# Expert layers: gate and up projections from fp32 to three fp32r products, row gathers one expert earlier, table rows in a ring of eight

## The edit

Gate and up are computed as three fp32r products of high and low parts: high times high, high times low, low times high. ScalarE makes the high parts of the weights and of the turned rows, VectorE the low parts by subtraction. The normalisation moves from VectorE to ScalarE, as a scale and a bias, and so the table holds minus mean times reciprocal deviation. Weights of gate and up may be loaded anew once they are split. The split weights have one buffer in the first expert stage and two in the second. XN, the turned rows and guT go from two buffers to one. The rows are gathered up to five experts ahead, the rows of the table lie in a ring of eight, and a loop pass has eight experts. The first expert stage ends with its semaphores cleared and a barrier.

```diff
-                experts(nc, x_rows, tab1, x1, ring, ..., slot_token, "a")
+                experts(nc, x_rows, tab1, x1, ring, ..., slot_token, "a", 1)
...
-            experts(nc, x2, tab2, out_rows, ring, ..., slot_token, "b")
+            experts(nc, x2, tab2, out_rows, ring, ..., slot_token, "b", 2, last=True)
...
+    PASS = 2 * RING
+    AHEAD = RING + 1
...
-        tab = [sb(f"tab{k}", [P, E + 2], F32) for k in range(RING)]
+        tab = [sb(f"tab{k}", [P, E + 2], F32) for k in range(PASS)]
...
-        XN = [sb(f"xn{k}", [P, D], F32) for k in range(2)]
-        XT = [sb(f"xt{k}", [P, KD, P], F32) for k in range(2)]
+        XN = sb("xn", [P, D], F32)
+        xt_hi = sb("xt_hi", [P, KD, P], F32R)
+        xt_lo = sb("xt_lo", [P, KD, P], F32R)
+        W_hi, W_lo = ([sb(f"w_{name}{k}", [P, 2 * GU], F32R) for k in range(SPLIT)] for name in ("hi", "lo"))
...
     def _(sp):
-                for part, done in enumerate((gate_done, up_done, down_done)):
+                for part, done in enumerate((*w_made, down_done)):
                     sp.wait_ge(done, e - RING + 1)
-                    ring.load(sp, e, k, part)
+                    ring.load(sp, e, k % RING, part)
...
     def _(pool):
             def body(i, k, e):
                 pool.tensor_copy(stored[k][:, :], slot_token[:, bass.ds(e, 1)]).then_inc(stored_made, 1)
-                if not beyond(e + RING - 1):
-                    fetch(e + RING - 1, (k + RING - 1) % RING)
+                if known(e) and e == 0:
+                    fetch(e + RING, k + RING)
+                if not beyond(e + AHEAD):
+                    fetch(e + AHEAD, (k + AHEAD) % PASS)
...
     def _(dve):
-            def norm(i, e, k):
-                ...
+            def low_w(e, k, part):
+                at = columns(part)
+                dve.wait_ge(w_hi_made[part], e + 1)
+                dve.tensor_tensor(W_lo[k % SPLIT][:, at], W[k % RING][:, at], W_hi[k % SPLIT][:, at],
+                                  ALU.subtract)\
+                   .then_inc(w_made[part], 1)
+
+            def low_xt(e):
+                dve.wait_ge(xt_hi_made, e + 1)
+                dve.tensor_tensor(xt_lo[...], x_ps[:, :], xt_hi[...], ALU.subtract).then_inc(xt_made, 1)
...
             def body(i, k, e):
                 if not beyond(e + 2):
-                    norm(i + (k + 2) // RING, e + 2, (k + 2) % RING)
+                    low_w(e + 2, k + 2, 0)
+                    low_xt(e + 2)
                 if not beyond(e + 1):
                     mul(e + 1, k + 1)
+                if not beyond(e + 2):
+                    low_w(e + 2, k + 2, 1)
                 dve.wait_ge(down_done, e + 1)
                 wait(dve, added, (e - 1) * 16)
                 dve.tensor_scalar(result[k % 2][:, :], down_ps[k % 2][:, :],
...
     def _(act):
+            def norm(i, e, k):
+                act.wait_ge(rows_in[k % RING], 16 * rounds(i, k))
+                act.wait_ge(tab_in[k % PASS], i * 16 + (k // PASS) * 16 + 16)
+                wait(act, x_turned, e)
+                tab_k = tab[k % PASS]
+                act.activation(XN[:, :], XG[k % RING][:, :], ACT.Identity, bias=tab_k[:, E:E + 1],
+                               scale=tab_k[:, E + 1:E + 2]).then_inc(xn_made, 1)
+
+            def high_w(i, e, k, part):
+                at = columns(part)
+                act.wait_ge(ring.landed[part][k % RING], 16 * rounds(i, k))
+                wait(act, (gate_done, up_done)[part], e - SPLIT + 1)
+                act.activation(W_hi[k % SPLIT][:, at], W[k % RING][:, at], ACT.Copy)\
+                   .then_inc(w_hi_made[part], 1)
+
+            def high_xt(e):
+                act.wait_ge(x_turned, e + 1)
+                act.activation(xt_hi[...], x_ps[:, :], ACT.Copy).then_inc(xt_hi_made, 1)
...
             def body(i, k, e):
+                later = (i, e + 2, k + 2)
+                if not beyond(e + 2):
+                    norm(*later)
                 if not beyond(e + 1):
                     silu(e + 1, k + 1)
                 act.wait_ge(gu_turned, e + 1)
                 act.activation(guT[...], gu_ps[:, :], ACT.Copy).then_inc(guT_made, 1)
                 if not beyond(e + 2):
-                    copy_xt(e + 2, k)
+                    high_w(*later, 0)
+                    high_xt(e + 2)
+                    high_w(*later, 1)
...
     def _(pe):
             def project(bank, k, part):
                 for c in range(KD):
-                    mm = pe.matmul(bank[:, :], XT[k % 2][:, c, :], w[:, at:at + IN],
-                                   start=(c == 0), stop=(c == KD - 1))
+                    high, low = W_hi[k % SPLIT][:, at], W_lo[k % SPLIT][:, at]
+                    pe.matmul(bank[:, :], xt_hi[:, c, :], high, start=c == 0, stop=False)
+                    pe.matmul(bank[:, :], xt_hi[:, c, :], low, start=False, stop=False)
+                    mm = pe.matmul(bank[:, :], xt_lo[:, c, :], high, start=False, stop=c == KD - 1)
...
+    if not last:
+        nc.clear_and_free_semaphores(sems)
+        nc.all_engine_barrier()
```

More of the change, by code:

```diff
@@ L106, in pick, with keep_stats @@
                                  ALU.not_equal)
-    def keep_stats(self, dve, E, mv, rstd):
-        dve.tensor_copy(self.table[:, :, E], mv[:, :, 0])
+    def keep_stats(self, dve, E, shift, rstd):
+        dve.tensor_copy(self.table[:, :, E], shift[:, :])
         dve.tensor_copy(self.table[:, :, E + 1], rstd[:, :])
@@ L186, in build_program @@
                 far.close()
-                experts(nc, x_rows, tab1, x1, ring, T, E, D, KD, IN, KI, ident, slot_token, "a")
+                experts(nc, x_rows, tab1, x1, ring, T, E, D, KD, IN, KI, ident, slot_token, "a", 1)
             mixer(nc, x1, x2, out_rows, tab2, counts2, group, count_rows, NG, KD, MC, R, PAST, E, D, L, T, mixer_w,
@@ L192, in build_program @@
                 find_slots(nc, T, E, marks, cnt2, counts2, slot_token, ring, "b")
-            experts(nc, x2, tab2, out_rows, ring, T, E, D, KD, IN, KI, ident, slot_token, "b")
+            experts(nc, x2, tab2, out_rows, ring, T, E, D, KD, IN, KI, ident, slot_token, "b", 2, last=True)
 class Marks:
@@ L266, in first_routing @@
         neg_mean = [sb(f"neg_mean{b}", [P, GT], F32) for b in range(2)]
-        shift = [sb(f"shift{b}", [P, GT], F32) for b in range(2)]
         kept = [sb(f"kept{b}", [P, GT, 2], F32) for b in range(2)]
@@ L410, in normal @@
                     act.activation(XN[b][:, j, :], X[b][:, j, :], ACT.Identity,
-                                   bias=shift[b][:, j:j + 1], scale=kept[b][:, j, 1:2])\
+                                   bias=kept[b][:, j, 0:1], scale=kept[b][:, j, 1:2])\
                        .then_inc(xn_made, 1)
@@ L496, in body @@
                     pool.wait_ge(rstd_made, s + 1)
-                    pool.tensor_tensor(shift[b][:, :], neg_mean[b][:, :], kept[b][:, :, 1], ALU.mult)\
+                    pool.tensor_tensor(kept[b][:, :, 0], neg_mean[b][:, :], kept[b][:, :, 1], ALU.mult)\
                         .then_inc(shift_made, 1)
@@ L765, in _, with experts @@
             add_slots(E // QUAD - 1)
-def experts(nc, src, table, dst, ring, T, E, D, KD, IN, KI, ident, slot_token, tag):
+def experts(nc, src, table, dst, ring, T, E, D, KD, IN, KI, ident, slot_token, tag, SPLIT, last=False):
     GU = KD * IN
+    PASS = 2 * RING
+    AHEAD = RING + 1
     with ExitStack() as ctx:
@@ L778, in psum @@
             return ctx.enter_context(nc.psum_tensor(f"m{tag}_{name}", [P, n], F32))
+        sems = []
         def sem(name):
-            return ctx.enter_context(nc.semaphore(f"m{tag}_{name}"))
+            sems.append(nc.alloc_semaphore(name=f"m{tag}_{name}"))
+            return sems[-1]
         W = ring.W
         XG = [sb(f"xg{k}", [P, D], F32) for k in range(RING)]
-        tab = [sb(f"tab{k}", [P, E + 2], F32) for k in range(RING)]
-        fetched = [sb(f"fetched{k}", [P, 1], I32) for k in range(RING)]
-        stored = [sb(f"stored{k}", [P, 1], I32) for k in range(RING)]
+        tab = [sb(f"tab{k}", [P, E + 2], F32) for k in range(PASS)]
+        fetched = [sb(f"fetched{k}", [P, 1], I32) for k in range(PASS)]
+        stored = [sb(f"stored{k}", [P, 1], I32) for k in range(PASS)]
         zero = sb("zero", [P, 1], F32)
-        mark = sb("mark", [P, 2 * RING], F32)
-        XN = [sb(f"xn{k}", [P, D], F32) for k in range(2)]
-        XT = [sb(f"xt{k}", [P, KD, P], F32) for k in range(2)]
+        mark = sb("mark", [P, 2 * PASS], F32)
+        XN = sb("xn", [P, D], F32)
+        xt_hi = sb("xt_hi", [P, KD, P], F32R)
+        xt_lo = sb("xt_lo", [P, KD, P], F32R)
+        W_hi, W_lo = ([sb(f"w_{name}{k}", [P, 2 * GU], F32R) for k in range(SPLIT)] for name in ("hi", "lo"))
         act_g = [sb(f"act_g{k}", [P, IN], F32) for k in range(2)]
         gu = [sb(f"gu{k}", [P, IN], F32) for k in range(2)]
-        guT = [sb(f"guT{k}", [P, KI, P], F32) for k in range(2)]
+        guT = sb("guT", [P, KI, P], F32)
         result = [sb(f"result{k}", [P, D], F32) for k in range(2)]
```

(109 more changed lines are left out.)

## The program it belongs to

```python
def _moe_forward(hidden_states, gate_w, w_gate, w_up, w_down):   # 64 experts, top 8, inner 384
    ...
    probs = jax.nn.softmax(logits, axis=-1)
    topk_p, topk_i = jax.lax.top_k(probs, TOP_K)
    ...
    dispatch = dispatch.at[flat_e, pos].set(x_rep, mode='drop')   # at most 128 rows for an expert
    g = jax.nn.silu(jnp.einsum('ech,eih->eci', dispatch, w_gate))
    u = jnp.einsum('ech,eih->eci', dispatch, w_up)
    y = jnp.einsum('eci,ehi->ech', g * u, w_down)
    ...
x = x + 0.5 * _L0_ffn_ref(_layernorm(x, axis=-1), ...)
x = x + _L0_attn_ref(_layernorm(x, axis=-1), ...)
x = x + 0.5 * _L0_ffn_ref(_layernorm(x, axis=-1), ...)
```

## Where the time went without the edit

| | |
|---|---|
| median of three runs | 2874.76 us |
| profiled execution, its own time | 2879.17 us |
| its span | 2877.6 us |
| TensorE matmul busy | 2648.9 us (92%) |
| VectorE busy | 1456.5 us (51%) |
| ScalarE busy | 1162.6 us (40%) |
| GpSimd busy | 838.2 us (29%) |
| gate, `ma_` and `mb_` | 512 records each, 491 and 492 ns mean |
| up, `ma_` and `mb_` | 512 records each, 486 and 487 ns mean |
| down, `ma_` and `mb_` | 384 records each, 593 and 602 ns mean |
| ScalarE, 512 columns out of PSUM in the mixer (L1456) | 593 ns mean |
| loads of weights, issue to landing | 192 a stage, 768 KB each, 7.1 and 7.2 us |

### Its profile

The page is one execution under the profiler, slowest core; times in us unless marked ns, Lnnn a source line. Parts: engine busy times, 40 slices in busy tenths (PEclk is TensorE's granted clock), DMA queues, the critical chain, the costliest instruction groups (busy, mean ns, idle before and its releaser), DMA issues. The chain is left out here.

```text
span 2877.6 us, 35925 instructions
## 1 busy us (share of the span) xinstructions
PE 2648.9 (92%) x11266; PEld 1869.9 (65%) x11266; DVE 1456.5 (51%) x3275; ACT 1162.6 (40%) x1987; POOL 838.2 (29%) x1204
## 2 busy tenths in 40 slices
PE   8968999999959999999999999999998599999997
PEld 7965555555547777777777777777776455555554
DVE  6852222222256777786776877777875322222121
ACT  5631111111136566565565665665664011111111
POOL 2103455445411112111122112121112144444443
PEclk9858999999979999999999999999999599999999
DMA  7867999999821011110011110111101599999996
GB/s 237 258 194 274 337 338 334 322 341 335 247 67 44 1 48 48 46 48 34 16 48 48 46 48 16 34 48 46 48 34 35 185 301 329 324 341 327 332 313 179
DMA packets 145698, 478.47 MB, mean 166 GB/s; under 512 B 32705, under 2 KB 32961, under 8 KB 145217
## 3 DMA queue, kind: packets, MB, share of 16 engines
q1 hardware_dynamic: 102602, 368.16, 36.0%
q0 software_dynamic: 43008, 109.34, 14.4%
HBM read 401.65 MB, written 92.57 MB: 172 GB/s over the span
## 5 line engine op out<-in xcount | busy, mean ns | idle before, releaser
L1544 PE MATMUL c_chunk<-c_xt_hi,w_in_hi 128*128 128x512 f32 x1024 | 415.6, 406 | 6.3 <-ACT c_temp L1441 4.5
L1545 PE MATMUL c_chunk<-c_xt_lo,w_in_hi 128*128 128x512 f32 x1024 | 408.7, 399 | 0.0
L1546 PE MATMUL c_chunk<-c_xt_hi,w_in_lo 128*128 128x512 f32 x1024 | 407.9, 398 | 0.0
L1532 POOL TENSOR_TENSOR c_gated<-c_gated,c_silu_z 128x512 f32<-128x512 f32 x128 | 167.0, 1305 | 550.2 <-ACT c_silu_z L1456 549.8
L1232 DVE SCALAR_TENSOR_TENSOR c_temp<-c_xs,c_taps,c_temp 128x512 f32<-128x512 f32 x384 | 287.3, 748 | 41.0 <-ACT c_temp L1441 30.2
L1544 PEld LDWEIGHTS c_chunk<-c_xt_hi,w_in_hi 128*128 128x128 f32 x1024 | 195.2, 191 | 54.1 <-ACT c_temp L1441 6.9
L1546 PEld LDWEIGHTS c_chunk<-c_xt_hi,w_in_lo 128*128 128x128 f32 x1024 | 194.8, 190 | 47.8
L1545 PEld LDWEIGHTS c_chunk<-c_xt_lo,w_in_hi 128*128 128x128 f32 x1024 | 195.0, 190 | 44.3
L62 POOL TENSOR_TENSOR c_rstd<-c_mv,minus_half 128x4 f32<-128x4 f32 x32 | 40.2, 1256 | 617.8 <-DVE c_neg_mean L1291 593.6
L1586 PE MATMUL c_out<-c_w_out_hi,c_half_hi 128*128 128x512 f32 x512 | 206.9, 404 | 13.0 <-ACT c_half_hi L1377 13.0
L1587 PE MATMUL c_out<-c_w_out_lo,c_half_hi 128*128 128x512 f32 x512 | 201.9, 394 | 0.0
(11 more groups left out here) (209 smaller groups left out, 5166.4 us busy)
## 6 DMA issues: line engine op xcount, KB each, us to landing
ma_w<-moe_w SPq DMA_DIRECT2D x192, 768.0 KB, 7.1
mb_w<-moe_w SPq DMA_DIRECT2D x192, 768.0 KB, 7.2
r_x<-x SPq DMA_DIRECT2D x16, 1024.0 KB, 5.5
x<-x SPq DMA_DIRECT2D x16, 1024.0 KB, 6.7
c_x<-x SPq DMA_DIRECT2D x16, 1024.0 KB, 5.6
x<-c_x POOLq DMA_DIRECT2D x16, 1024.0 KB, 4.8
out<-c_x POOLq DMA_DIRECT2D x16, 1024.0 KB, 6.9
w_stage<-w_in SPq DMA_DIRECT2D x16, 256.0 KB, 5.6
```

The source lines that it names most:

```text
L1532: pool.tensor_tensor(gated[:, m, :], gated[:, m, :], silu_z[m % 2][:, :], ALU.mult)\
L1544: pe.matmul(bank, a[0], b[0], start=start, stop=False)
L1545: pe.matmul(bank, a[0], b[1], start=False, stop=False)
L1546: return pe.matmul(bank, a[1], b[0], start=False, stop=stop)
```

## Timing with the edit

The edit cost 4.7% of the run time.

The changed kernel took 3021.56 us (median of four runs, 3002.71 to 3052.27) beside 2878.28 us before: a ratio of 1.047, with a 95% interval from 1.042 to 1.052. The changed kernel is slower by about 139 us. Its profiled execution took 3002.71 us, with a span of 3001.1 us.

What follows compares the result with a forecast made beforehand. Transfers were to absorb most of TensorE's saving: 8.3 us an expert takes 26 us off over 128 experts, the stages' last experts 7 us more, start and barrier 8 us back; 2875 - 25 = 2850 us, 8 in 10 between 2785 and 2890.

Steps and rivals of the forecast that it cites:

- TensorE needs 7.4 us an expert by fp32r: Expert stages: gate and up products in fp32r save 1.1 us of 8.50, so TensorE alone would need 7.4 us.
- VectorE gains some 5 us of subtractions: Expert stages: seven 512-column subtractions of 0.68 us, normalisation gone, about 6 us of an expert's 8.5; fits if running ahead.
- the chain of stores: Expert stages: adding stores follow one another, each 7.8 us to landing plus some 0.7 us until the next, 8.5 us.
- The other side: Expert stages: longer VectorE subtraction delays GpSimd's store issue, chain 8.8 us, about 2910 us; slower by over 0.5%: chance 0.18.
- 8.3 us an expert: Expert stages: most of the 1.1 us saved turns into waiting for transfers; 26 us off over 128 experts.
- the share of 1.01: DMA share in the expert stages before, at 332 GB/s; it may count waiting as work, so some room exists.
- The last experts of a stage run faster: Last four experts of each stage, no loads behind them: nearer 7.4 us each, giving 7 us more.
- the start costs some 4 us a stage: Start of each expert stage: splitting the first expert's weights before its first product, and the barrier; 8 us back.
- The earlier gather and the longer table ring add nothing: Expert stages: these two parts of the change give nothing of their own, since TensorE hardly idles now.

## Looking back

### Why the prediction was wrong

The main cause of the 139 us is this. In the changed kernel VectorE subtracts 128x1536 numbers, with both operands in SBUF, twice an expert for 1.75 us each. An indirect DMA that GpSimd begins to issue while such a subtraction is under way is held up until the subtraction is over: one that began 0.09 us behind it ended 1.50 us after it, where an issue alone takes 1.62 us. The stores are adds that wait for one another, so each delay of an issue goes straight into the stage. A landing store releases both engines, the subtraction starts 0.09 us ahead of the next issue, and 81 of 128 issues took over 2 us, mostly 3.15 in place of 1.62 us. With the subtraction cut to 16 columns the kernel took 2896.63 us in place of 3016.93; with it kept, but held until the store was issued, 2862.09 us. So 120 of the 139 us go with the subtraction itself, and 155 us with its place in the order. The second is more than the whole loss; there the loads of weights, too, are issued later after a store, and what each of the two gave isn't parted. Two subtractions added to the kernel before cost 47 us with SBUF operands and nothing with one operand in PSUM (2929.65 and 2876.36 us beside 2882.64).

The Trainium skill, "SBUF — State Buffer", section "Who interferes with whom", says that a VectorE instruction with two SBUF inputs contends with a GpSimd instruction that reads SBUF, and that the order of issue decides who blocks. The traces agree for GpSimd as the one blocked: a mark of 0.19 us took 1.48 us until the subtraction was over, a gather's issue of 0.95 us took 1.81 us, an issue that was ahead of the subtraction kept its 1.62 us, and with an operand in PSUM nothing grew. They show no block the other way: a subtraction that started during a store's issue took 1.83 us at most, 1.75 us alone. The same section infers that `tensor_tensor` leaves alone the descriptors that GpSimd makes for a DMA, since they need the write interface; here the issue of an indirect DMA grew by 1.5 us, and the measurement decides. Which part of the issue waits isn't shown.

The steps of the prediction, one by one:

- *TensorE needs 7.4 us an expert by fp32r.* Right. Products of 384 columns start 0.17 us apart at full clock, and with the down loads cut TensorE ran without a gap at 7.50 us an expert.
- *VectorE gains some 5 us of subtractions, about 6 us in all, and that fits.* **This step failed.** As busy time it fits (100.12 of 200 us), but the subtraction was costed on its own engine alone. What it does to GpSimd was left out of the sum, and GpSimd's issue was on the chain of stores that the prediction itself had found at 8.5 us an expert. Measured in its place: an issue of 3.15 in place of 1.62 us, and 9.41 and 9.79 us an expert.
- *The other side: the subtraction holds up the store's issue, and the chain grows to 8.8 us, 2910 us.* The right mechanism, at 0.18 and mis-sized. It allowed 0.3 us for each expert; measured were 9.41 and 9.79 us an expert, against 8.65 and 8.77 before. A long issue adds 1.5 us, and after one the next store came 10.5 us later on average, after a short one 8.0 us. What was missed is the lockstep: two result tiles tie both engines to the same landing. With four tiles only 19 of 128 issues were long, and the time was 2930.26 us.
- *8.3 us an expert, since the share of 1.01 might count waiting as work.* Too hopeful. With the subtraction held until the store was issued it is 8.6 us, at a DMA share of 1.00 and 333 GB/s, as before. Taking 704 KB from an expert's loads brought it to 7.5 and 7.8 us. The transfers were as full as TensorE, and the faster products give nearly nothing until they carry less.
- *The last experts of a stage run faster; the start costs some 4 us a stage.* The start cost 5.9 and 5.0 us: from the last instruction on the experts' slots to the first store it was 27.1 and 27.8 us before, 33.0 and 32.8 us after. The ends gave more than the 7 us counted: the last four distances between stores sum to 28.5 and 30.3 us before, and to 22.6 and 23.7 us after, 12 us less in the two stages.
- *The earlier gather and the longer table ring add nothing.* Nothing here contradicts it, and no run took them alone.

What stays open: without the subtraction the changed kernel is still about 17 us over before. There many loads of weights are issued right after a store (117 of 360 within 2 us) and stores land in 8.5 us, though the DMA engines are less full (0.92). Where the splits wait for the store, it lands in 7.8 us at a share of 1.00. That bunched loads delay the store fits, but the release of the weights was not put back alone, so it isn't shown. How much of the gain from four result tiles comes from TensorE's shorter waits and how much from fewer long issues isn't parted either.

### What to carry to other kernels

When work moves to VectorE, look for what GpSimd does at the same time: a long operation with two SBUF inputs holds up its indirect DMAs (here 3.15 in place of 1.62 us) and even its smallest instruction (1.48 in place of 0.19 us), and it matters where GpSimd issues transfers that wait for one another. Cure it by order (hold the long operation until the issue is past; here that is one wait, and it brought 155 us) or by an operand in PSUM. And before speeding up a full engine, read the DMA share of the same stretch: with both at their limit, a faster engine gives its time to the transfers.

### What the runs showed of the hardware

- Whether the issue is blocked depends on who is first. A subtraction that starts 0.09 us ahead costs the issue 1.5 us; in 24 cases one that started up to 1.5 us behind cost nothing (at most 1.65 us). The subtraction itself took 1.83 us at most, whoever was first.
- TensorE's clock followed the gaps. In the changed kernel it waited 5.01 us for a low part until 511.15 us, and the gate's products then started 0.32 us apart in place of 0.17 us, at a granted clock of 0.50 (1.2 GHz) from 511 to 514 us; from 515 to 517 us it was 1.00 (2.4 GHz) again. Over 500 to 700 us the granted clock was 0.92, before the change 1.00.

```profile
511.15 0.66 PE L1012 MATMUL ma_gate<-ma_w_hi,ma_xt_hi 128*128 128x384 f32 x1 [5.01 <-DVE ma_w_lo L910]
...
512.25 0.52 PE L1012 MATMUL ma_gate<-ma_w_hi,ma_xt_hi 128*128 128x384 f32 x1
...
512.57 0.52 PE L1013 MATMUL ma_gate<-ma_w_lo,ma_xt_hi 128*128 128x384 f32 x1
```
